# Forward Fourier modes kept in one copy: partner rows made on VectorE, first mixing weights loaded sooner

**Trace summary.** One profiled execution on the slowest core, in us unless ns is written; L12 is line 12 of the kernel. 1 busy time (PEld: TensorE's weight loads), 2 busy tenths in 40 slices (PEclk: granted clock), 3 DMA queues, 4 the chain that ended last, 5 costly groups with the idle time before them and its releaser, 6 DMA issues.

```text
span 2743.3 us, 34783 instructions
## 1 busy us (share of the span) xinstructions
PE 2146.6 (78%) x12978; PEld 1066.9 (39%) x12978; DVE 2021.8 (74%) x2280; ACT 1404.3 (51%) x1757; POOL 975.5 (36%) x555
## 2 busy tenths in 40 slices
PE   0000099999999999996999999956777999888895
PEld 0000033333333333332555555536775555444452
DVE  8999989999999999997888888840003665555453
ACT  1111189888888888885777777720002221221110
POOL 1000035663456556546765656621000222111121
PEclk9999999999999999998999999988888999999997
DMA  9999789999999999988677777779998999999999
GB/s 400 431 431 421 325 273 353 340 342 342 344 340 350 329 344 354 338 278 331 251 272 274 276 274 270 253 261 332 397 400 333 409 417 417 417 417 417 417 417 379
DMA packets 420187, 957.95 MB, mean 349 GB/s; under 512 B 13996, under 2 KB 326108, under 8 KB 375932
## 3 DMA queue, kind: packets, MB, share of 16 engines
q1 hardware_dynamic: 230332, 594.31, 57.7%
q0 software_dynamic: 52208, 201.95, 18.5%
q10 hardware_dynamic: 137488, 159.53, 17.4%
HBM read 662.00 MB, written 293.60 MB: 348 GB/s over the span
## 4 chain that ended last, share of the span: by engine, by line
PE 29%; DMA 16%; DVE 5%; issue 2%; ACT 0%; SPq 0%; POOL 0%; ACTq 0%; DVEq 0%
DMA out<-arena 8%; PE psum L1104 8%; PE psum L985 7%; PE psum L1078 5%; PE psum L1033 4%; DMA arena<-modes_in 4%; PE psum L999 3%; DVE arena L1255 3%; DMA arena<-modes_out 2%; PE psum L1094 2%; DVE arena L1275 1%; DMA arena<-x_scratch 1%; DVE arena L1402 0%; DVE arena L1314 0%; DMA modes_in<-arena 0%
## 5 line engine op out<-in xcount | busy, mean ns | idle before, releaser
L484 PE MATMUL psum<-mix_u,wcur 128*64 128x512 f32 x2048 | 880.0, 592 | 2.1 <-DVE mix_u L588 2.1
L484 PE MATMUL psum<-mix_v,wcur 128*64 128x512 f32 x2048 | 880.0, 592 | 0.0
L1104 PE MATMUL psum<-tab_irow_icol,inv_t 128*128 128x512 f32 x1024 | 491.1, 603 | 48.9 <-ACT inv_t L1226 47.4
L484 PEld LDWEIGHTS psum<-mix_u,wcur 128*64 128x64 f32 x2048 | 278.0, 136 | 589.4 <-issue 581.5
L1402 DVE TENSOR_TENSOR arena<-arena,psum 128x1024 f32<-128x1024 f32 x256 | 312.5, 1221 | 225.6 <-PE psum L1104 220.1
L1418 POOL TENSOR_TENSOR arena<-arena 128x1024 f32<-128x1024 f32 x128 | 349.2, 2736 | 231.5 <-PE psum L985 185.8
L389 POOL COPY mix_v<-mix_u 64x2321 f32<-64x2321 f32 x126 | 383.8, 3046 | 13.8 <-PE psum L484 6.0
L752 DVE SCALAR_TENSOR_TENSOR tiles<-psum,pcur,tiles 128x2048 f32<-128x2048 f32 x128 | 300.6, 2349 | 49.9 <-PE psum L484 49.8
L759 DVE SCALAR_TENSOR_TENSOR tiles<-tiles 128x2048 f32<-128x2048 f32 x128 | 316.9, 2476 | 4.0
L530 ACT ACTIVATE tiles<-tiles,pcur 128x2048 f32<-128x2048 f32 x128 | 268.2, 2095 | 98.1 <-DVE tiles L759 94.3
L1448 POOL DMA_DIRECT2D out<-arena x128 | 115.3, 905 | 562.6 <-DVE arena L1402 562.6
(11 more groups left out here) (188 smaller groups left out, 2063.4 us busy)
## 6 DMA issues: line engine op xcount, KB each, us to landing
arena<-x_scratch SPq DMA_DIRECT2D x254, 1024.0 KB, 8.8
mix_u<-x SPq DMA_DIRECT2D x120, 1280.0 KB, 9.5
tiles<-x SPq DMA_DIRECT2D x64, 2048.0 KB, 12.4
x_scratch<-tiles ACTq DMA_DIRECT2D x128, 1024.0 KB, 8.9
out<-arena POOLq DMA_DIRECT2D x128, 1024.0 KB, 42.2
arena<-L_conv_w_real POOLq DMA_DIRECT2D x7, 4096.0 KB, 22.0
arena<-L_conv_w_imag POOLq DMA_DIRECT2D x7, 4096.0 KB, 31.4
arena<-modes_in SPq DMA_DIRECT2D x8, 2048.0 KB, 32.2
```

The lines of the kernel that those rows point to most:

```text
L484: last = nc.tensor.matmul(bank(k * 4 + q, 512, C, e * C), wcur[j][:, e, m * C:(m + 1) * C], taps[e][:, r0:r0 + 2, m:m + W], start=(m == 0) ...
L1104: last = nc.tensor.matmul(bank(n % 2 * 2 + a), TS[n % 2][:, a * P:(a + 1) * P], icol, start=True, stop=True)
```

**Old kernel.**

| what | value |
|---|---|
| median of 3 runs | 2747.92 us (2746.04 to 2749.49) |
| the profiled execution's own time | 2745.33 us |
| its span | 2743.3 us |
| PE, DVE, ACT, POOL busy | 78%, 74%, 51%, 36% |
| granted TensorE clock, mean | 0.957 |
| page part 2, rate of DMA in the last 8 of 40 slices | 417 417 417 417 417 417 417 379 GB/s |
| page part 5, PE L985 (row transforms) | 262.5 us busy, 33.1 idle before, 33.0 of it ended by DVE L1255 |
| page part 5, DVE L1255 (sums) x128 | 254.7 us busy, 1991 ns each |
| page part 6, load of modes_in (L920) | x8, 2048 KB each, median 32.2 us to landing |
| page part 6, weights | 4096 KB each, two per chunk |
| page part 6, modes_out stores | x64, 128 KB each |
| trace, DVE L1314 (negation of a whole image) | 1.21 us for 64x2048 |

**Computes.**

```python
x_ft = jnp.fft.rfft2(x)                                  # x group-normalised
top = jnp.einsum('bixy,ioxy->boxy', x_ft[:, :, :32, :32], w1)
bot = jnp.einsum('bixy,ioxy->boxy', x_ft[:, :, -32:, :32], w2)
out_ft = zeros; out_ft[:, :, :32, :32] = top; out_ft[:, :, -32:, :32] = bot
x = x + jnp.fft.irfft2(out_ft, s=(256, 256))
```

**Modification.** modes_in holds each image once. XB has two parts, real and imaginary, written by one store per image, and the channel's two parts lie on neighbouring partitions. The odd rows of XM are made on chip: a VectorE stream shuffle swaps each even partition with its odd neighbour, and a multiplication by -1 or 1 per partition (alt) gives the sign. The column table has its signs changed to fit. GpSimd issues the modes of a chunk ahead of its weights, in one queue. The last image's modes of chunk 0 go from XB straight into XM. The weights of chunk 0 are issued in part (50 of 64 output channels) before GpSimd's last difference, 46 of 64 of chunk 1 behind the rest of chunk 0. ED has four buffers where it had three. The inverse tables load sooner, the first output tile is stored in four parts, and the load of modes_out for the second image is issued later.

```diff
-        xd = nc.dram_tensor("modes_in", (P, B, 2, KX, M2), F32, kind="Internal").ap()
+        xd = nc.dram_tensor("modes_in", (P, B, KX, M2), F32, kind="Internal").ap()
-            NXF, NE = 4, 3
+            NXF, NE = 4, 4
...
                 # ScalarE, last image
-                    store(B - 1, 0, 8, first_stored)
+                    for r in range(2):
+                        act.dma_start(XM[0][r:P:2, 2 * B - 2, :],
+                                      XB[:, r, 0:MC // M2, :].rearrange("p k m -> p (k m)")).then_inc(first_moved, 16)
...
                 # VectorE
-                    def negate(k0, k1):
-                        nc.vector.tensor_scalar(XB[:, 2, k0:k1, :], XB[:, 1, k0:k1, :], -1.0, None,
-                                                ALU.mult).then_inc(neg_done, 1)
+                    def turn(j, b0, b1, n):
+                        to, of = XM[j][:, 2 * b0 + 1:2 * b1:2, :], XM[j][:, 2 * b0:2 * b1:2, :]
+                        v.stream_shuffle(to, of, [lane ^ 1 for lane in range(32)]).then_inc(x_turned, 1)
+                        dve.wait_ge(x_turned, n + 1)
+                        v.tensor_scalar(to, to, alt[:, 0:1], None, ALU.mult).then_inc(x_ready, 1)
+                    dve.wait_ge(x_loaded[0], 16)
+                    turn(0, 0, B - 1, 0)
+                    dve.wait_ge(first_moved, 32)
+                    turn(0, B - 1, B, 1)
                     for r in range(NRO):
...
+                        ch = r // 2 + 1
+                        if h == 0 and ch < 2 * NCH:
+                            dve.wait_ge(x_loaded[ch % 2], (ch // 2 + 1) * 16)
+                            turn(ch % 2, 0, B, ch + 1)
...
                 # GpSimd
                     for h in range(2 * B * NG):
                         t = h // 2
+                        if h == 2 * B * NG - 1:
+                            pool.wait_ge(f_col_done, (B - 1) * PARTS)
+                            ...
+                            weights(0, 0, W0_EARLY)
...
-                    weights(0, 0, C)
-                    weights(1, 0, C // 2)
-                    pool.wait_ge(modes_stored, B * 48)
-                    weights(1, C // 2, C)
+                    weights(0, W0_EARLY, C)
+                    pool.wait_ge(modes_stored, (B - 1) * 16)
+                    modes(0, B - 1)
+                    weights(1, 0, W1_EARLY)
+                    pool.wait_ge(f_col_done, B * PARTS)
+                    pool.wait_ge(modes_stored, B * 16)
+                    pool.wait_ge(first_moved, 32)
+                    modes(1, B)
+                    weights(1, W1_EARLY, C)
                     for ch in range(2, 2 * NCH):
                         pool.wait_ge(mixed, 2 * (ch - 1))
+                        modes(ch, B)
                         weights(ch, 0, C)
```

More of the change, by code:

```diff
@@ L84, in constants @@
     put("sign", np.stack([np.where(p < C, 1.0, -1.0)] * 2, 1))
+    put("alt", np.stack([np.where(p % 2 == 0, -1.0, 1.0)] * 2, 1))
     put("npix", np.full((1, B), float(NPIX)))
@@ L98, in constants @@
     cc, ss = np.cos(a), np.sin(a)
-    fc = np.concatenate([cc, -ss, cc, -ss], 1)
-    fs = np.concatenate([-ss, -cc, ss, cc], 1)
+    fc = np.concatenate([cc, ss, cc, ss], 1)
+    fs = np.concatenate([-ss, cc, ss, -cc], 1)
     fcol = np.stack([fc, fs], 1).reshape(2, P, 2, 4 * M2).transpose(1, 0, 2, 3)
@@ L122, in program @@
         x1 = nc.dram_tensor("x1_scratch", (NQ, H, 2, C, W), F32, kind="Internal").ap()
-        xd = nc.dram_tensor("modes_in", (P, B, 2, KX, M2), F32, kind="Internal").ap()
+        xd = nc.dram_tensor("modes_in", (P, B, KX, M2), F32, kind="Internal").ap()
         yd = nc.dram_tensor("modes_out", (2 * B, KX, M2, C), F32, kind="Internal").ap()
-        xd_part = xd.rearrange("(c a) b r k m -> a c b r k m", a=2)
+        xd_part = xd.rearrange("(c a) b k m -> c a b (k m)", a=2)
         x_bc = x.rearrange("b c h w -> (b c) (h w)")
@@ L780, in program @@
             x1_kept = [place(176, 16).rearrange("p (a c w) -> p a c w", a=2, c=CG)]
-            TF = table(ph, ["frow", "fcol", "both", "ident"])
+            TF = table(ph, ["frow", "fcol", "both", "ident", "alt"])
             frow = TF["frow"][0].rearrange("p (a m) -> p a m", a=2)
             fcol = TF["fcol"][0].rearrange("p (a k m) -> p a k m", a=2, k=2)
-            both, ident = TF["both"][0], TF["ident"][0]
-            NXF, NE = 4, 3
+            both, ident, alt = TF["both"][0], TF["ident"][0], TF["alt"][0]
+            NXF, NE = 4, 4
             XWF = [place(k, 16).rearrange("p (a c w) -> p a c w", a=2, c=CG) for k in XW_AT] + x1_kept
             ED = [[place(k, 4).rearrange("p (c w) -> p c w", c=CG // 2) for k in pair]
[L788 to L791, removed]
+                  for pair in ((56, 60), (160, 164), (168, 172), (96, 100))]
+            RS = [place(k, 2) for k in (54, 104, 106, 108)]
+            A = [place(k, 34).rearrange("p (a m c) -> p a m c", a=2, c=C) for k in (0, 126)]
+            XB = place(110, 16)[0:C, :].rearrange("p (r k m) -> p r k m", r=2, k=KX)
             junk = [place(50, 4).rearrange("p (a w) -> p a w", a=2)]
@@ L803, in program @@
             f_col_done, col_act, col_dve = (sem("fwd_" + n) for n in ("col", "col_act", "col_dve"))
-            neg_done, modes_stored, first_stored = sem("fwd_neg"), sem("fwd_stored"), sem("fwd_first_stored")
+            mean_added, modes_stored, first_moved = sem("fwd_mean"), sem("fwd_stored"), sem("fwd_first_moved")
             n2, spread_done, sum_done, var_done, std_done, cur = (
@@ L828, in program @@
             YS = [low[:, i * M2 * C:(i + 1) * M2 * C] for i in range(2)]
-            w_loaded = [sem(f"mode_loaded{i}") for i in range(2)]
             p_loaded = [sem(f"mode_weights{i}") for i in range(2)]
+            x_loaded = [sem(f"mode_in{i}") for i in range(2)]
+            x_turned, x_ready = sem("mode_in_turned"), sem("mode_in_ready")
+            W0_EARLY, W1_EARLY = 50, 110 - 64
             y_stored = [sem(f"mode_stored{i}") for i in range(2)]
@@ L833, in program @@
             views = [[a.rearrange("i o x y -> i o (x y)") for a in pair] for pair in ((wr1, wi1), (wr2, wi2))]
-            xm = xd.rearrange("p b r k m -> p (b r) (k m)")
+            xm = xd.rearrange("p b k m -> p b (k m)")
             NCH = KX * M2 // MC // 2
@@ L890, in _ @@
                 def _(sp):
-                    for n in ("frow", "fcol", "both", "ident"):
+                    for n in ("frow", "fcol", "both", "ident", "alt"):
                         sp.dma_start(*TF[n]).then_inc(f_tab, 16)
@@ L903, in _ @@
                                          ).then_inc(f_loaded[t % NXF], 16)
[L905 to L923, removed]
+                    for n in ("irow", "icol"):
+                        sp.dma_start(*T[n]).then_inc(tab, 16)
                     def x_load(t):
@@ L956, in _ @@
                         if t >= NX:
-                            sp.wait_ge(stored[t % NX], t // NX * 32)
+                            sp.wait_ge(stored[t % NX], t // NX * 32 + (96 if t % NX == 0 else 0))
                         x_load(t)
-                        if t == IN_W0 or t % NG == 3 and 0 < t // NG < B - 1:
+                        if t == NX - 1 or t % NG == 3 and 0 < t // NG < B - 1:
                             y_load(t // NG + 1)
@@ L964, in _ @@
                 def _(pe):
-                    pe.wait_ge(f_tab, 64)
+                    pe.wait_ge(f_tab, 80)
                     for b in range(B):
@@ L1060, in _ @@
                         if h == 0:
-                            pe.wait_ge(w_loaded[j], (r // 4 + 1) * 16)
-                            pe.wait_ge(p_loaded[j], (r // 4 + 1) * 32 + 32 * j)
+                            pe.wait_ge(p_loaded[j], (r // 4 + 1) * 32 + 32)
+                            pe.wait_ge(x_ready, r // 2 + 2)
                         if r == 1:
@@ L1147, in copies @@
                             if c >= 1:
-                                act.wait_ge(modes_stored, c * 48)
+                                act.wait_ge(modes_stored, c * 16)
                         act.wait_ge(f_col_done, c * PARTS + m + 1)
@@ L1153, in copies, with store @@
                         last.then_inc(col_act, 1)
[L1155 to L1161, removed]
+                    def store(c, k0):
+                        act.wait_ge(mean_added, c + 1)
+                        act.dma_start(xd_part[:, :, c, k0 * M2:KX * M2],
+                                      XB[:, :, k0:KX, :].rearrange("p r k m -> p r (k m)")).then_inc(modes_stored, 16)
                     for g in range(4):
@@ L1182, in _ @@
                         if u % 16 == 13:
-                            store(c, 0, KX, modes_stored)
+                            store(c, 0)
                     root(B - 1)
                     copies(B - 1, 0)
-                    store(B - 1, 0, 8, first_stored)
+                    act.wait_ge(f_row_done, B * NRF)
+                    act.wait_ge(sums_done, 2 * B * NG)
+                    act.wait_ge(diff_done, 2 * B * NG)
```

(62 more changed lines are left out.)

**Forecast.** The prediction took the mixing to be bound by DMA at 397 GB/s. The mixing's end 49 us sooner (2035 instead of 2084) and some 6 us more from the forward stage gave 2693 us, range 2679 to 2709.

**Outcome.** Run time went down by 1.7%.

The changed kernel takes 2701.14 us (median of 4 runs, 2697.68 to 2705.87) against 2746.98 us before: ratio 0.9834, 95% interval 0.9816 to 0.9851, so 46 us or 1.7% faster. The profiled execution took 2697.68 us, the fastest of the four, so that a comparison of single traces gives a little more than 46.

The account below looks back on a forecast made before the run.

Parts of the forecast that it names:

- the mixing is bound by its transfers: Mixing stage: DMA is full at 397 GB/s, TensorE busy two thirds of the time; DMA stays the limit after the change.
- The head of the mixing: Start of mixing: chunk 0 starts near 1829 us, just behind the last columns, 31 us sooner.
- shuffle and sign: Mixing, on-chip making of the odd rows: estimated 4 us a chunk, hidden behind the weights.
- five sixths of chunk 0's weights: Forward stage's end: this share of the weights is issued near 1791 us and landed by about 1812.
- the size of the gain behind chunk 0: Mixing: chunk 2 near 1880 us, chunks 3 to 7 every 26.4 us, stage end near 2035 instead of 2084.
- The forward stage: Stage before mixing: no negation (1.2 us an image) and slack from a fourth buffer save some 6 us more.
- The inverse stage: Last stage: bound by DMA at 417 GB/s, it only moves with its start.
- The feared side: Mixing, GpSimd's one queue: modes land late, shuffle stands ahead of each chunk, eight chunks of 36 us, about 2755 us.
- Its price of 2755 us: Kernel time if everything in GpSimd's one queue makes eight chunks of 36 us eat the head start.
- Its first half: Mixing: with everything in GpSimd's one queue, the modes land late.

**Why the prediction was right, and where it missed.**

**The outcome and its cause.** The prediction was 2693 us, in a range of 2679 to 2709, and the kernel took 2701.14. The main cause of the 46 us is that chunk 0 of the mixing starts 40 us sooner, at 1820.4 us in the trace, before at 1860.3: 10 of the 40 come from a shorter forward stage, 30 from a shorter wait behind it (5.4 us, before 35.2). Another 6 us are gained behind chunk 0. The mixing goes through eight chunks of 256 modes, and with two chunk buffers the loads of chunk 2 wait until chunk 0 is mixed, so a delay of chunk 0 passes to the end. That was shown with the bytes held equal: with chunk 1's first weights put ahead of chunk 0's modes in the same queue, chunk 0 waited 14.8 us longer behind the last columns, the mixing from there took as long as before (216.5 against 217.0 us), and the kernel took 2714.59 us, 13.5 more.

**What it is made of.** Four parts, each run alone, the first three by undoing them in the changed kernel, the fourth by adding it to the kernel before:

| part | measured by | us |
|---|---|---|
| first weights issued into the trough | undone: 2713.86 us | 12.7 |
| modes moved once instead of twice | loaded twice again: 2710.97 us | 9.8 |
| negation off VectorE in the forward stage | put back: 2709.56 us, one run | 8.4 |
| chunk 0's loads not sharing DMA with chunk 1's weights | weights held back in the kernel before: 2736.85 us | 10.1 |

They sum to 41 of the 46; the fourth, with the wrong order put into the changed kernel, cost 13.5 there. With the first three undone together the kernel took 2736.63 us, 35.5 more than the changed kernel (29 to 38 by the interval), so they add up. The direct move of the last image's modes, the earlier stores of the first output tile and the moved table loads were not run alone; what each is worth is not shown.

**That the mixing is bound by its transfers** held. Before, DMA was full at 397 GB/s through the steady part while TensorE was busy for 107 of 144 us; in the changed kernel each of the last six chunks still ends a wait of TensorE for weights. The Trainium skill's page "DMA: Bandwidth & Descriptors", section "Queues, rings and completion order", says that each DMA engine takes turns between the queues that have work. The trace before agrees: chunk 0's 2 MB of modes, in SyncE's queue, needed 35.4 us beside the weights in GpSimd's. From 1825 to 1860 us SyncE's queue moved 2.2 of 14.0 MB in 2124 packets, GpSimd's 10.0 MB in 2508 larger ones.

**The head of the mixing.** The prediction put chunk 0 at 1829 us, 4 us behind the last columns, and it came 5.4 us behind them. The 4.2 us of shuffle and sign (2.12 + 1.28 + 0.43 + 0.35) lie on the path here, and only here. The step was right, though with little to spare: the modes of the first seven images landed at 1814.8 us, only 1.3 us before VectorE was free to turn them. The early weights were needed for it: without them chunk 0 waited 19.0 us. (The prediction called them five sixths of chunk 0's weights; the kernel issues 50 of 64 output channels early, which is 78%.)

**The step that missed is the size of the gain behind chunk 0.** The prediction had chunk 2 start 51 us after chunk 0, then 26.4 us a chunk, at 397 GB/s throughout, and 206 us from chunk 0's start to the end of the mixing, 17 less than before. Measured were 217.0 us, 6.4 less than the 223.4 before. Half of the miss is ahead of chunk 2: it started 56.9 us after chunk 0, as late as before (56.7). Its loads were issued at 1843.8 us, when chunk 0 was mixed and DMA had stood at 88 GB/s for 7 us with no free buffer. The prediction allowed 28 us from there to its start, and it took 33.5. DMA moved only 233 GB/s in the first 8 of them and 405 after that, and 12.0 MB in all, 1.5 MB more than one chunk is.

The other half is the pace: chunks 2 to 7 came 27.6 us apart at 377 GB/s, while DMA ran at 393 to 404 GB/s between the chunks' borders and fell to 185, 339, 299 and 340 GB/s in the 6 us behind the issues of chunks 4 to 7. Those dips miss 6.6 us at 400 GB/s. What the prediction left out is the time from the mixed chunk to the flow of the next bytes, which must be covered by the loads still under way. The traces of the changed kernel, of the kernel before and of the kernel with the modes loaded twice bear it out: in the borders of chunks 4 to 7, where the chunk ahead was complete 7.2 to 8.9 us after the new loads were issued, the 6 us behind the issue had 393 to 402 GB/s, and where it was complete after 2.1 to 5.5 us, they had 185 to 371. With fewer bytes a chunk is complete sooner, so the dips come. Loading the modes twice brought the rate back to 396 GB/s and cost 1.6 us a chunk, not the 2.6 that the bytes alone would.

**The forward stage** gave back 10.0 us where 6 were forecast, from the negation that goes and from a fourth buffer for the sums and differences (ED), and only the first of the two reasons is borne out. (Seven negations of 1.2 us are 8.4 us already.) With the negation put back, and the fourth buffer kept, the last columns ended at 1826.4 us, as late as before (1825.1) and not as in the changed kernel (1815.1). That is one execution, but over all eight traces of the two kernels and their variants the four with the negation end them at 1823.8 to 1829.1 us and the four without at 1812.8 to 1820.6. The 33 us that TensorE waited for the sums are still there (34.1), so the fourth buffer took nothing off them. The means of the two groups are 9.3 us apart, 1.3 us for each of seven images: a 1.2 us operation on VectorE was worth about its own time, VectorE being the engine that TensorE waits for there.

**The inverse stage** moved with its start: 659.6 us from the end of the mixing to the end before, 658.5 after.

**The feared side**, modes landing late in GpSimd's one queue and the shuffle then ahead of every chunk, did not come: the median load of modes landed 8.7 us after its issue, and inside the loop the shuffle and sign (5.0 to 6.1 us, where the prediction had 4) ended before TensorE could start the chunk. Its price of 2755 us does not follow from its terms either: chunk 0 at 1829, seven steps of 36 us and a last chunk of 22.8 end the mixing at 2104, 20 us later than before, which with the 6 us of the forward stage gives about 2762. Its first half is real if the queue is in the wrong order, as the run with chunk 1's weights ahead showed: there chunk 0's modes needed 27.5 us to land, in the changed kernel 14.0.

**What to carry to other kernels.**

Where a chain of double-buffered chunks begins, everything that the first chunk needs goes first in the queue and, if memory allows, into the trough before the stage: with two buffers, a late first chunk was lost in full here while DMA idled. Saved bytes pay in full only as long as the loads under way reach far enough past the moment in which the other buffer comes free (7.2 us were enough here, 5.5 were not); beyond that part of them turns into idle time of DMA. A small operation on an engine that another engine waits for is worth its whole time, repeated by its count, however little of the page it fills.

**What the runs showed of the hardware.**

- The stream shuffle of 128x1792 took 2.12 us at the head of the mixing, and that of 128x2048 took 3.2 to 4.4 us inside the loop. The Trainium skill's page "VectorE: DVE Perf Modes", section "The perf-mode tier table (the rule you actually need)", has about 2400 ns for 2048 elements of bf16 and the same tier for fp32; the first agrees with it by its size, the others are up to 1.8 times that. The multiplication by a sign of 128x2048 took 1.7 us in the median and up to 2.5 us, 1.28 us for 128x1792 at the head. DMA ran at about 400 GB/s in both places, so full DMA alone does not explain it. TensorE was idle during the first and mixing during the others, which no run separates; the cause stays open. It cost nothing, as no chunk but the first waited for it.
- The addition of one column (64x1) on VectorE took 2.32 us inside the forward stage (in the kernel before at 1795.58, with a difference running on GpSimd from 1795.08 to 1797.88) and 0.14 us near its end (in the changed kernel at 1788.06), where GpSimd had no difference left to compute.
